# Cross-attention and quantised feed-forward on one core: orders behind the last head, biases and affine rows in PSUM, block 27 in turn 7, input buffers by even and odd tiles

## The edit

The input buffers are two sets taken in turn by even and odd tiles, and the copies go. In turn 7 the steps of block 27 come three slots earlier, and its up product (both halves through `bank_prep`, the bias added by VectorE) and GELU are in the turn; the rounding of block 26 and the results of block 24 leave the turn for the stretch behind it. Behind the last head, the orders on all four engines are new. The bias products of blocks 28 to 31 are issued ahead of the waits for their inputs, blocks 25 and 26 get their biases by a product in PSUM and leave it through ScalarE, and the affine rows of groups 1 and 2 and some group constants are read from PSUM.

```diff
-        def move(eng, copy, dst, src, turn, chunk0, done):
-            if turn.exists(n_tiles):
-                need(eng, xc_lo, at_tile(turn, BLOCKS, BLOCKS - 1), n_blocks)
-                copy(dst[:, :, chunk0:chunk0 + KC, :], src[:, :, chunk0:chunk0 + KC, :]).then_inc(done, 1)
+        def inputs_of(tile):
+            return (xc_h, xc_l) if tile % 2 == 0 else (odd_h, odd_l)
+        rows_bank = k["bank"][3]
+        def d_affine_rows(g):
+            return (lnw_row[:], lnb_row[:]) if g == 0 else (rows_bank[:, 0:DIM], rows_bank[:, DIM:2 * DIM])
...
# TensorE, in the turn
-                    if turn.first == n_tiles - 1:
-                        d_turn_in(0)
+                        if turn.first == n_tiles - 1 and j == 11:
+                            d_turn_in(0)
+                        if turn.first == n_tiles - 1 and j in (12, 13):
+                            d_up_half(0, j - 12)
...
+                def d_up_bias(d, half):
...
+                    pe.matmul(d_up_bank(d, half)[:], ident[:], b1_row[:, cols], start=True, stop=False)
+
+                def d_up_half(d, half):
+                    pe.wait_ge(d_hT, group_of(d) + 1)
...
                     for c in range(KC):
...
+                        mm = pe.matmul(d_up_bank(d, half)[:], d_hT_of(d, d + 1)[:, c * P:(c + 1) * P], w1T[:, c, cols],
+                                       start=d == 0 and c == 0, stop=c == KC - 1)
...
# TensorE, behind the last head
                 head_scores(last_head, last_pair, 1)
+                d_out(0, 0, (0, 1, 2, 3))
                 d_values(0)
-                ff_turn_in(late_b)
-                ff_up(late_b, 0)
-                d_up_half(0, 0)
                 d_values(1)
-                ff_up(late_b, 1)
-                for s in range(BLOCKS):
+                for s in range(1, BLOCKS):
                     d_out(0, s, (0, 1, 2, 3))
-                d_up_half(0, 1)
-                for s in range(BLOCKS):
-                    d_out(1, s, (0, 1))
                 turn_probs(last_pair)
+                d_out(1, 0, (0, 1))
+                d_out(1, 1, (0, 1))
                 d_values(2)
                 d_values(3)
+                d_out(1, 2, (0, 1))
+                d_out(1, 3, (0, 1))
                 for s in range(BLOCKS):
                     d_out(1, s, (2,))
                 for s in range(BLOCKS):
                     d_out(1, s, (3,))
+                late_turn_mid(late_a, g_q, bank_s)
+                late_turn_in()
+                d_up_bias(1, 0)
+                late_down(late_a, bank_s)
+                late_up(0)
+                d_up_bias(1, 1)
+                late_up(1)
+                d_biases(2)
                 d_turn_in(1)
                 d_up_both(1)
-                ff_turn_mid(late_a, late_b)
                 d_up_both(2)
-                ff_down(late_a)
+                d_turn_mid(0)
+                d_down(0)
                 d_turn_in(2)
+                d_biases(3)
                 d_up_both(3)
-                ff_turn_mid(late_b, late_b, b_quant)
-                d_turn_mid(0)
-                ff_down(late_b)
-                d_down(0)
+                late_turn_mid(late_b, b_quant, bank_ff)
+                late_down(late_b, bank_ff)
+                d_biases(4)
                 d_up_both(4)
...
# GpSimd, behind the last head
                 last_shift()
-                g_up(late_a, g_tmp[:], g_add[:])
                 last_probs()
                 last_probs_low()
+                g_up(late_a, g_tmp[:], g_add[:])
                 g_back(late_a, g_tmp[:], g_add[:])
+                late_h_rounds()
+                result(late_z, late_turn, 0)
+                d_g_rounds(0)
+                d_power(0, 1, d_fa, d_fp)
+                d_power(1, 1, d_fa2, d_fp2)
+                d_power(0, 2, d_fa, d_fp)
+                d_h_rounds(1)
+                d_power(1, 2, d_fa2, d_fp2)
                 g_up(late_b, b_tmp, b_const[2])
+                d_h_rounds(2)
                 g_back(late_b, b_tmp, b_const[2])
...
# VectorE, in turn 7
+                        if turn.first == n_tiles - 1 and j in (12, 13):
+                            first_up_out(j - 12)
+                def first_up_out(half):
...
+                    dve.tensor_tensor(d_up_of(0)[:, cols], bank_prep[:], b1_row[:, cols], ALU.add).then_inc(d_upo, 1)
...
# VectorE, behind the last head
                 last_scores()
+                ff_out(late_z, late_turn, 0)
                 a_low(0)
-                ff_quantised(late_b, fq_pool, h_tmp, h_top, h_q, fq_done)
                 last_sums()
-                ff_up_out(late_b, 0)
                 a_low(1)
-                ff_up_out(late_b, 1)
-                late_mid_constants()
+                ff_mid_constants(late_a)
+                ff_group_constants(late_b)
+                last_turned_out()
+                d_mid_constants(0)
                 a_low(2)
                 a_low(3)
+                ff_quantised(late_a, gq_pool, g_tmp, g_top, g_q, gq_done)
+                ff_quantised(late_b, fq_pool, h_tmp, h_top, h_q, fq_done)
                 d_add(0)
                 d_add(1)
                 d_stats(1)
                 d_add(2)
                 d_add(3)
-                d_stats(2)
                 d_norm(1)
                 d_inner_stats(1)
-                d_mid_constants(0)
+                d_stats(2)
+                d_affine(1)
+                d_group_constants(1)
                 d_norm(2)
                 d_inner_stats(2)
-                d_affine(1)
-                d_group_constants(1)
+                d_h_quantised(1)
+                late_mid_constants()
                 d_affine(2)
                 d_group_constants(2)
-                d_h_quantised(1)
-                ff_quantised(late_a, gq_pool, g_tmp, g_top, g_q, gq_done)
-                d_h_quantised(2)
-                ff_quantised(late_b, gq_pool, b_tmp, b_const[3], b_quant, gq_done)
-                ff_out(late_a, late_turn, 1)
                 d_g_quantised(0)
                 d_mid_constants(1)
+                d_h_quantised(2)
                 d_mid_constants(2)
-                ff_out(late_b, late_turn, 2)
+                late_residual(late_a, 1)
+                ff_quantised(late_b, gq_pool, b_tmp, b_const[3], b_quant, gq_done)
+                d_g_quantised(1)
                 d_mid_constants(3)
+                d_g_rounds()
                 d_residual(0)
-                d_g_quantised(1)
+                d_g_quantised(2)
+                late_residual(late_b, 2)
                 d_mid_constants(4)
-                d_g_rounds()
-                d_g_quantised(2)
                 d_residual(1)
```

More of the change, by code:

```diff
@@ L583, in first_bank @@
             return (bank_s, bank_t, bank_ff, k["bank"][3])[u]
-        xc_h, xc_l, next_h, next_l = (k[n] for n in ("xc_h", "xc_l", "next_h", "next_l"))
+        xc_h, xc_l, odd_h, odd_l = (k[n] for n in ("xc_h", "xc_l", "odd_h", "odd_l"))
         x_ring, late, ff_area = k["x_ring"], k["late"], k["ff_area"]
@@ L656, in main @@
         d_gelu, d_gq, d_gr, d_grv, d_gdone, d_tmid, d_gT = (sem("d_" + n) for n in ("gelu", "gq", "gr", "grv", "gdone", "tmid", "gT"))
-        d_fl2, d_dn, d_res, d_y, d_stored, d_omm, d_added = (sem("d_" + n) for n in ("fl2", "dn", "res", "y", "stored", "omm", "added"))
+        d_fl2, d_dn, d_res, d_y, d_stored, d_omm, d_added, d_rows = (sem("d_" + n) for n in ("fl2", "dn", "res", "y", "stored", "omm", "added", "rows"))
         LN_STEPS, GY_STEPS, FA_STEPS, FA2_STEPS, FQ_STEPS, GQ_STEPS, OUT_STEPS = 3, 5, 3, 3, 4, 4, 2
@@ L876, in _, with project @@
             def _(pe):
-                def project(dst, w_h, w_l, j, chunk0):
+                def project(dst, w_h, w_l, j, chunk0, tile):
                     for c in range(KC):
                         cols = slice(c * INNER + j * HEAD, c * INNER + (j + 1) * HEAD)
-                        for i, (w, t) in enumerate(passes(w_h, w_l, xc_h, xc_l)):
+                        for i, (w, t) in enumerate(passes(w_h, w_l, *inputs_of(tile))):
                             mm = pe.matmul(dst[:], w[:, cols], tile_chunk(t, chunk0 + c),
@@ L889, in q_project, with k_project @@
                         if j == 0:
-                            need(pe, x_moved, turn, n_tiles, 2)
-                        project(product_bank(j, "q"), wq_h, wq_l, j, 0).then_inc(q_mm, 1)
-                def k_project(n, j):
+                            need(pe, xc_lo, at_tile(turn, BLOCKS, BLOCKS - 1), n_blocks)
+                        project(product_bank(j, "q"), wq_h, wq_l, j, 0, turn.first).then_inc(q_mm, 1)
+                def k_project(turn, n, j):
                     if n.exists(n_heads):
@@ L897, in k_project @@
                             pe.wait_ge(gy_step, 3 * BLOCKS)
-                        project(product_bank(j, "k"), wk_h, wk_l, j, KC).then_inc(k_mm, 1)
+                        project(product_bank(j, "k"), wk_h, wk_l, j, KC, turn.first).then_inc(k_mm, 1)
                 def head_scores(n, pair, odd):
```

(93 more changed lines are left out.)

142 lines of the change are left out of this document (80 added, 62 removed).

## What the kernel has to compute

```
h  = layernorm(x)                                     # x, context: 64 batches x 64 tokens x 256
q  = rms_norm(h @ q_w + q_b, nq_s)                    # 16 heads of 128
k  = rms_norm(context @ ki_w + ki_b, nki_s)
v  = context @ vi_w + vi_b
x  = x + softmax(q k^T / sqrt(128)) v @ o_w + o_b     # inside each batch of 64 tokens
z  = bf16(layernorm(x))
t  = bf16(layernorm(z) * ln_w + ln_b)
t  = bf16(mx_quant(t) @ mx_quant(W1)^T + b1)          # 256 -> 1024
t  = bf16(gelu_tanh(t))
t  = bf16(mx_quant(t) @ mx_quant(W2)^T + b2)          # 1024 -> 256
out = x + bf16(z + t)
# mx_quant: groups of 32 along the row share one exponent, 8-bit steps
```

## The kernel as it stood

| | |
|---|---|
| median of 3 runs | 1159.17 us (1158.54 to 1160.21) |
| the profiled execution, its time and its span | 1159.25 us, 1157.5 us |
| TensorE busy | 1071.2 us (93%) |
| VectorE busy | 960.1 us (83%) |
| ScalarE busy | 722.6 us (62%) |
| GpSimd busy | 653.7 us (56%) |
| TensorE busy from 990 to 1010 us | 19.95 of 20 us |
| TensorE busy from 1050 to 1070 us | 14.43 of 20 us |
| TensorE busy from 1090 to 1110 us | 2.69 of 20 us |
| VectorE busy from 1090 to 1110 us | 18.41 of 20 us |
| TensorE busy from 1130 to 1140 us | 1.57 of 10 us |
| copies `xc_l<-next_l` (VectorE) | 14, median 0.422 us |
| copies `xc_h<-next_h` (ScalarE) | 14, median 1.046 us |

### One profiled run, no edit

How to read it: one execution, slowest core, us unless ns; L and a number is a source line. 1 busy time by engine, 2 the same in 40 slices (tenths; PEclk the granted TensorE clock), 3 DMA queues, 4 the chain that set the end, 5 groups by cost and what they waited for, 6 DMA issues and landing times.

```text
span 1157.5 us, 26537 instructions
## 1 busy us (share of the span) xinstructions
PE 1071.2 (93%) x10555; PEld 739.1 (64%) x10611; DVE 960.1 (83%) x2137; ACT 722.6 (62%) x1015; POOL 653.7 (56%) x759
## 2 busy tenths in 40 slices
PE   7888999999999999999999999999999999998564
PEld 7655666666666666666666666666666666665433
DVE  6988987878898888888889888888888887787574
ACT  4555566566766676667666667667666666765232
POOL 2335633555666666566566666556666655555455
PEclk9999999999999999999999999999999999999877
DMA  9310000000000000000000000000000000000000
GB/s 359 102 61 28 15 11 10 11 10 6 15 15 15 11 15 15 16 6 15 15 16 15 16 10 15 15 15 6 16 15 6 7 6 6 6 6 6 1 10 23
DMA packets 20955, 27.97 MB, mean 24 GB/s; under 512 B 1936, under 2 KB 17888, under 8 KB 20320
## 3 DMA queue, kind: packets, MB, share of 16 engines
q1 hardware_dynamic: 20672, 26.22, 6.7%
q10 hardware_dynamic: 160, 0.04, 0.0%
HBM read 22.06 MB, written 4.19 MB: 23 GB/s over the span
## 4 chain that ended last, share of the span: by engine, by line
PE 73%; DVE 10%; ACT 5%; issue 4%; POOL 4%; POOLq 0%; DVEq 0%
PE bank L882 24%; PE bank L962 12%; PE bank L931 12%; PE bank L915 6%; PE bank L945 6%; PE bank L1005 2%; PE bank L975 2%; PE bank L1095 2%; PE bank L1076 2%; PE bank L1055 1%; PE bank L1199 1%; PE bank L988 1%; PE bank L1179 1%; DVE a_l L1907 1%; PE bank L1088 1%
## 5 line engine op out<-in xcount | busy, mean ns | idle before, releaser
L1268 ACT ACTIVATE p_T<-bank 64x1024 f16<-64x1024 f16 x128 | 130.2, 1017 | 101.3 <-PE bank L975 99.7
L1907 DVE SCALAR_TENSOR_TENSOR a_l<-bank,vecs,a_h 128x512 f16<-128x512 f32 x124 | 92.6, 747 | 79.1 <-ACT a_h L1314 79.0
L962 PE MATMUL bank<-wo_h,a_h 128*128 128x256 f16 x480 | 130.7, 272 | 13.6 <-issue 13.5
L962 PE MATMUL bank<-wo_h,a_l 128*128 128x256 f16 x480 | 130.8, 273 | 0.0
L962 PE MATMUL bank<-wo_l,a_h 128*128 128x256 f16 x480 | 130.8, 272 | 0.0
L1501 POOL TENSOR_TENSOR shifted<-scores,row_max 128x512 f32<-128x512 f32 x63 | 65.6, 1042 | 101.3 <-DVE row_max L1879 101.3
L1278 ACT ACTIVATE q_h<-bank,vecs 128x512 f16<-128x512 f32 x128 | 87.9, 687 | 45.2 <-PE bank L882 45.0
L1660 DVE TENSOR_TENSOR v_l<-bank,v_h 128x512 f16<-128x512 f32 x128 | 88.0, 688 | 32.5 <-ACT v_h L1296 32.0
L1298 ACT ACTIVATE k_h<-bank,vecs 128x512 f16<-128x512 f32 x128 | 87.4, 683 | 33.3 <-PE bank L882 33.1
L1512 POOL TENSOR_TENSOR shifted<-scores,row_inv 128x512 f32<-128x512 f32 x63 | 65.7, 1043 | 70.6 <-DVE row_inv L1913 70.5
L915 PE MATMUL bank<-k_h,q_h 128*128 128x64 f16 x1024 | 103.0, 193 | 1.1 <-DVE k_l L1885 1.1
(11 more groups left out here) (368 smaller groups left out, 3496.8 us busy)
## 6 DMA issues: line engine op xcount, KB each, us to landing
x_ring<-in_x_dram SPq DMA_DIRECT2D x32, 128.0 KB, 2.1
c_in<-in_ctx_dram SPq DMA_DIRECT2D x30, 128.0 KB, 2.0
out_dram<-y_out SPq DMA_DIRECT2D x27, 128.0 KB, 1.7
raw_k<-in_L_xattn_ki_w_dram SPq DMA_DIRECT2D x4, 512.0 KB, 5.6
raw_q<-in_L_xattn_q_w_dram SPq DMA_DIRECT2D x4, 512.0 KB, 9.9
raw_v<-in_L_xattn_vi_w_dram SPq DMA_DIRECT2D x1, 2048.0 KB, 18.0
x_ring<-in_L_xattn_nq_s_dram SPq DMA_DIRECT2D x1, 1024.0 KB, 9.5
ff_area<-in_L_xattn_nki_s_dram SPq DMA_DIRECT2D x1, 1024.0 KB, 11.3
```

The lines of the kernel that those rows point to most:

```text
L962: mm = pe.matmul(bank_o[:, 0:DIM], a[:, quad % 2, h, s * P:(s + 1) * P], w[:, head * DIM:(head + 1) * DIM], start=h == 0 and i == 0, stop= ...
L1268: act.activation(dst, src, ACT.Identity).then_inc(p_out, 1)
L1907: dve.scalar_tensor_tensor(a_l[:, (u - 1) % 2, s, :], product_bank(j, "a")[:], value_bias(j), a_h[:, (u - 1) % 2, s, :], ALU.add, ALU.subt ...
```

## Forecast, written ahead of the run

It took TensorE as the bound up to about 1050 us, then a bound passing from engine to engine behind the last head. Terms 1 + 8 + 2 + 6 + 4 = 21 us gave 1138 us, range 1128 to 1150.

## Measured

The edit saved 2.3% of the run time.

The changed kernel takes 1133.00 us (median of 4 runs, 1132.43 to 1133.59) against 1159.69 us before (4 runs, 1158.54 to 1161.41). The ratio is 0.9769 with a 95% interval of 0.9752 to 0.9786, so it is 26.7 us faster. The profiled execution took 1132.43 us with a span of 1130.6 us.

What follows compares the result with a forecast made beforehand.

Steps and rivals of the forecast that it cites:

- Copies between input buffers: Up to about 1050 us: removing the 28 copies on ScalarE and VectorE, which have slack, brings 0 to 2 us; counted 1.
- The last turn: Turn 7 loses more VectorE work than it gains; counted 2 us, as TensorE idles 5.6 of the 20 us to 1070.
- Last probabilities earlier: Behind the last head: turning them ahead of heads 12 and 13's output products ends the last output product 8 us earlier.
- VectorE from the first residual to the quantised rows: 1087.5 to 1106.5 us: block 27's constants and blocks 30 and 31's affine and constants leave the front; 6 us.
- The last stretch: Last 51 us: biases off the waiting chain and fewer VectorE steps give 5 us; rounding every block remains, so 4 counted.
- Biases ahead of the waits: Last 51 us: bias products taken from the waiting chain, with fewer VectorE steps, should give 5 us together; 4 counted.
- The other side: New order: in-order queues block each other and block 27's GELU delays turn 7's softmax; 27 us lost, 1165 us; slower 0.04.

## Afterwards

### Why the prediction was right in its direction and sum, and which terms were mis-sized

The prediction was 1138 us, 1128 to 1150; measured are 1133.0 us against 1159.7 before. It was added up from five terms: 1 + 8 + 2 + 6 + 4 us. The main cause of the 26.7 us is a shorter chain of waits behind the last head, by new orders on the engines and by constants read from PSUM: from the last scores to the end the profiled executions took 95.4 us before and 71.8 after, 23.7 of the 26.9 us by which the spans differ. No single edit made it; the largest piece, 10.9 us, lies in the last stretch, the feed-forward of the last blocks. TensorE's mean granted clock from the last scores to the end rose from 0.79 to 0.90 of full speed.

That the sum came within 5 us is in part luck: one term was 2 us too large and the last one 7 us too small.

*Copies between input buffers, predicted 1 us: measured 3 to 4.* The step that failed was that they sit on engines with slack, so that TensorE hardly waits for them. It looked at direct waits in the projections alone. With even and odd buffers as the only change the kernel was 3.0 us faster (ratio 0.9968, 0.9957 to 0.9978), and the traces show 4.2 us, in steps of 0.67 us at five of the seven boundaries of tiles, 0.8 at the last and none at the first. ScalarE's two copies (1.99 us) stood ahead of the high part of a head's values and VectorE's two (0.4 and 0.8 us) ahead of the low part. Without them VectorE, which has no idle moment there, was 1.1 us earlier, and TensorE's waits for its later results shrank by 0.2 and 0.5 us. Which engine's copies count for how much was not tested apart. An engine 62% busy (ScalarE) or 83% (VectorE) can still hold up a bound one by its order.

*The last turn, predicted 2 us: about 1.5.* The argument was that it loses more VectorE work than it gains, and that holds: before, VectorE scaled the last scores 2.0 us after TensorE had them, behind steps of blocks 24 and 25; after, at once. Beyond the copies' share the turn is 1.5 us shorter in the profiled executions. With block 27's up product and GELU taken out of it again, it was another 1.6 us shorter. The number rested on too wide a window: of the 5.6 us that TensorE idles from 1050 to 1070 us, 3.3 lie behind the last scores and so not in the turn. And the steps did not vanish. Most of them stand behind the last scores now, where they bear on the next term.

*Last probabilities earlier, predicted 8 us at the last output product: 6.4, and 5.9 at the first residual.* The mechanism was right: turned ahead of the other work, they came 9.7 us sooner behind the last scores. The step that failed was to follow TensorE alone. In the new order VectorE computes constants of blocks 25 and 26 ahead of its half of the turned probabilities; beside GpSimd's rounding, two steps of 128x8 values took 1.66 and 1.89 us. So from the turning to the next products it took 4.9 us instead of 2.8. Another 1.1 us were given back because half of the output products of heads 12 and 13 now stand behind. And VectorE, which before had waited for the output product, was late for the first residual by its rounding of block 26 (2.1 us for a step that mostly takes 0.4). With the up products of blocks 26 and 27 and the output products put back ahead of the probabilities, these were turned 11.7 us later and the kernel was only 4.2 us slower.

*VectorE from the first residual to the quantised rows, predicted 6 us: 6.9.* The steps named, block 27's constants and the affine steps and constants of blocks 30 and 31, are gone from this stretch and account for 5.9 us (1.6 and 4.3). A further 1.7 us, which the prediction did not have, came from GpSimd's order: a step of blocks 28 and 29 that took 2.54 us beside a rounding step takes 0.87 with none beside it. One other step became 0.7 us longer. This rests on the two timelines; that order was not put back by itself. Rows in PSUM did nothing here: read from SBUF, the stretch took 11.47 us against 11.45.

*The last stretch, predicted 4 us: 10.9. This is the term that was mis-sized most.* It was argued that VectorE and GpSimd must still round every block, so that little could be gained. Three things were missed. First, that the rounding itself was slow where both engines read SBUF: steps of 1.22 us on VectorE and 1.91 on GpSimd took 2.8 each side by side. With rows and constants back in SBUF the kernel was 4.4 us slower. By the Trainium skill's page "SBUF — State Buffer", section "Who interferes with whom", a VectorE instruction with two SBUF inputs contends with a GpSimd instruction that reads SBUF; by that rule one operand in PSUM ends it, and the trace agrees: 2.82 and 1.22 us for the same step.

Second, the order: VectorE rounded block 29 after the constants of block 31, and TensorE waited 7.7 us for it with three blocks behind. With that order back the kernel was 3.8 us slower. Third, while TensorE waited its granted clock fell from full (1.00, 2.4 GHz) to half (0.50, 1.2 GHz), and two whole blocks ran so at 4.9 us, where 3.13 are enough. Filling the gap before block 29 in the kernel before with products that nobody uses made it 3.8 us faster (ratio 0.9969, 0.9957 to 0.9980). This is no further term beside the order, as the order is what closed the gap; it tells what closing it was worth. By the Trainium skill's page "TensorE: Matmul & The Clock Gate", Part 1, the gate has the states 1.2 and 2.4 GHz and follows how busy TensorE has been; the stretches of 0.50 and 1.00 agree.

Biases ahead of the waits, counted in the last term, are worth 2.4 us: so much slower was the kernel with each bias behind the wait for its input again (ratio 0.9790, 0.9771 to 0.9808, which overlaps that of the changed kernel). Undone one at a time, the three edits make 10.6 us together. That this is near the 10.9 us of the stretch is no proof that they add up, as they weren't undone together. And other parts of the change bear on this stretch that no run undid by themselves: the turning and down product of block 25 stand ahead of it now, and the results of blocks 25 and 26 leave through ScalarE.

*The other side* was that the in-order queues would block each other for 27 us. In the new order that shows at the last probabilities, where TensorE waits 2.9 us for VectorE and the next products come 2.1 us later behind the turning than before, and at the first residual, where VectorE is about half a microsecond late.

### What to carry to other kernels

Count a long idle stretch of the matrix engine twice: its length, and what the work behind it loses at the lower clock (here a wait of 7.7 us, and 3.8 us behind it). In a tail where VectorE and GpSimd work side by side, compare the duration of one step with that of the same step alone; where it is stretched, one operand in PSUM may give it back (2.82 to 1.22 us here), and where no large GpSimd step runs it gives nothing (0.88 and 0.87 us). An engine with slack on average is free only if no bound engine waits for the instruction that stands behind the one you look at.

### What the runs showed of the hardware

Small VectorE steps are not safe from GpSimd. One constant of 128x8 values takes 0.17 us in most of its 27 cases and took 1.89 us once; another has a median of 0.85 us and took 1.66 us at most. These longest cases each ran beside one of GpSimd's rounding steps of 1.91 us and ended with it:

```profile
1066.65 1.91 POOL L1661 TENSOR_TENSOR g_tmp<-ff_area,g_add 128x1024 f32<-128x1024 bf16 x1 [0.20 <-DVE g_top L164]
1066.93 1.66 DVE L161 TENSOR_SCALAR h_expo<-h_amax 128x8 int32<-128x8 int32 x1
1068.64 1.92 POOL L1665 TENSOR_TENSOR g_tmp<-g_tmp,g_add 128x1024 f32<-128x1024 f32 x1
1068.70 1.89 DVE L164 TENSOR_SCALAR h_top<-h_expo 128x8 f32<-128x8 f32 x1
```

Unused products of 512 columns, 30 in 6.64 us, paid in time: they kept the granted clock at 1.00 over the two blocks behind them, where it had been 0.50, and the kernel gained 3.8 us.
